# GNN layer with a residual norm: the second batch's feature products ahead of the first batch's first hop

## The diff under test

On TensorE the bias sum goes from behind the first transposition to the middle of the first features_b. The piecewise hop 1 of the first batch goes away: all features_b of the second batch and three of its four features_a tiles come first, then hop 1 in tile order as in every other batch. The fourth features_a tile stays between hop 1 and hop 2. ScalarE's queue issues the load of W1 and issues its half of the second batch's residual later; ScalarE and VectorE take their prologue work in another order, the low part of the bias goes from GpSimd to VectorE, and in the first iteration the second batch's g2 leaves earlier.

```diff
--- before.py
+++ after.py
@@ -338,8 +338,7 @@
             load_res(FIRST, range(NQ // 2))
             sp.dma_start(wv_sb[:, :, :], wv_d).then_inc(wv_loaded, 16)
             sp.dma_start(w_raw[:, :, WA:WA + D], wk_d[0]).then_inc(w0_loaded, 16)
-            for c, k in enumerate((2, 1)):
-                sp.dma_start(w_raw[:, :, c * D:(c + 1) * D], wk_d[k]).then_inc(wa_loaded, 16)
+            sp.dma_start(w_raw[:, :, 0:D], wk_d[2]).then_inc(wa_loaded, 16)
             load_a(FIRST, range(NQ // 2))
             load_res(SECOND, range(NQ // 2))
             load_x(THIRD)
@@ -408,6 +407,8 @@
                         mm = pe.matmul(ps, xl, w_high[:, dt, WA:WA + WB], start=False, stop=(dt == DT - 1))
                         if dt == DT - 1:
                             mm.then_inc(featB_done, 1)
+                    if dt == 0:
+                        sum_bias()
 
             def first_features_a(dt):
 
@@ -451,7 +452,7 @@
 
             def hop1(b, t, sources=range(NT)):
 
-                if t == 0 and b != FIRST:
+                if t == 0:
                     pe.wait_ge(g2_out, tile_of(b, NT - 1))
                 after(pe, hop_out, hop1_left(b, t) - HOP_BANKS)
                 ps = hop1_bank(b, t)
@@ -508,29 +509,27 @@
                 for _ in range(products):
                     pe.matmul(warm_ps, warm[:, 0:P], warm[:, :], start=True, stop=True)
 
-            def begin_hop1():
-
-                for j in range(NT):
-                    features_b(SECOND, j)
-                    for t in range(HOP_BANKS):
-                        hop1(FIRST, t, (j,))
+            def second_features():
+
+                for t in range(NT):
+                    features_b(SECOND, t)
+                features_a(SECOND, 0)
                 spread_si(SECOND)
-                for t in range(HOP_BANKS, NT):
-                    hop1(FIRST, t)
+                features_a(SECOND, 1)
+                features_a(SECOND, 2)
 
             def iteration(b, n=None, m=None):
-                if b != FIRST:
-                    hop1(b, 0)
-                    hop1(b, 1)
-                    if b == SECOND:
-                        spread_si(n)
-                    hop1(b, 2)
-                    hop1(b, 3)
+                hop1(b, 0)
+                hop1(b, 1)
+                if b == SECOND:
+                    spread_si(n)
+                hop1(b, 2)
+                hop1(b, 3)
                 if b == SECOND:
                     for t in range(NT):
                         features_b(FOURTH, t)
                 if n:
-                    for t in range(NT):
+                    for t in range(NT - 1 if b == FIRST else 0, NT):
                         features_a(n, t)
                 if b == LAST:
                     for sources in (range(NT // 2), range(NT // 2, NT)):
@@ -546,7 +545,6 @@
             warm_up(WARM_UPS[1])
             pe.wait_ge(ident_made, 1)
             turn_natural(FIRST)
-            sum_bias()
             warm_up(WARM_UPS[2])
             pe.wait_ge(folded_split, 1)
             first_features_b()
@@ -558,7 +556,7 @@
                 if t == 1:
                     turn_natural(SECOND)
             pe.wait_ge(ones_made, 1)
-            begin_hop1()
+            second_features()
             for b in range(B):
                 iteration(batch(b), next_to(b, 1), next_to(b, b_step(b)))
 
@@ -644,6 +642,16 @@
                 high_g1(b, 3)
                 if n:
                     exponential(n, 3)
+                if b == FIRST:
+                    high_g2(n, 0)
+                    high_g2(n, 1)
+                    high_alpha(n, 0)
+                    high_g2(n, 2)
+                    high_alpha(n, 1)
+                    high_g2(n, 3)
+                    high_alpha(n, 2)
+                    high_alpha(n, 3)
+                elif n:
                     high_alpha(n, 0)
                     if b == SECOND:
                         high_x(FIFTH, 0)
@@ -671,26 +679,27 @@
             act.preload_act_table(ACT.Exp)
             act.wait_ge(aw_spread, 1)
             act.copy(aw_row[:, :, :].rearrange("p m e -> p (m e)"), aw_ps).then_inc(aw_kept, 1)
+            act.dma_start(w_raw[:, :, D:2 * D], wk_d[1]).then_inc(wa_loaded, 16)
             for q in range(NQ // 2, NQ):
                 act.dma_start(a_blk[q * Q:(q + 1) * Q, FIRST.slot], a_d[FIRST.at, q]).then_inc(a_loaded[FIRST.slot], 16)
-            for q in range(NQ // 2, NQ):
-                act.dma_start(x_res[q * Q:(q + 1) * Q, SECOND.slot], res_d[SECOND.at, q]).then_inc(res_loaded[SECOND.slot], 16)
             high_x(FIRST, 0)
-            act.wait_ge(bk_loaded, 16)
-            act.wait_ge(ab_loaded, 16)
-            act.wait_ge(bias_dot_made, 1)
-            act.copy(bias_high[:, :], bias_rows[:, :]).then_inc(bias_high_made, 1)
             act.wait_ge(w0_loaded, 16)
             act.copy(w_high[:, 0, WA:WA + D], w_raw[:, 0, WA:WA + D]).then_inc(w0_high_made[0], 1)
             act.wait_ge(dots_made, 2 * DT)
             act.copy(w_high[:, :, WA + D:], w_raw[:, :, WA + D:]).then_inc(folded_high_made, 1)
             act.copy(w_high[:, 1, WA:WA + D], w_raw[:, 1, WA:WA + D]).then_inc(w0_high_made[1], 1)
+            act.wait_ge(bk_loaded, 16)
+            act.wait_ge(ab_loaded, 16)
+            act.wait_ge(bias_dot_made, 1)
+            act.copy(bias_high[:, :], bias_rows[:, :]).then_inc(bias_high_made, 1)
             high_x(FIRST, 1)
-            act.wait_ge(bias_summed, 1)
-            act.copy(bias_row[:, :], bias_ps).then_inc(bias_sum_kept, 1)
+            for q in range(NQ // 2, NQ):
+                act.dma_start(x_res[q * Q:(q + 1) * Q, SECOND.slot], res_d[SECOND.at, q]).then_inc(res_loaded[SECOND.slot], 16)
             act.wait_ge(wa_loaded, 2 * 16)
             for dt in range(DT):
                 act.copy(w_high[:, dt, 0:WA], w_raw[:, dt, 0:WA]).then_inc(wa_high_made, 1)
+            act.wait_ge(bias_summed, 1)
+            act.copy(bias_row[:, :], bias_ps).then_inc(bias_sum_kept, 1)
             leaky(FIRST, 0)
             exponential(FIRST, 0)
             high_g2(FIRST, 0)
@@ -698,13 +707,12 @@
             high_x(SECOND, 0)
             high_x(SECOND, 1)
             exponential(FIRST, 1)
-            high_g2(FIRST, 1)
+            for t in range(1, NT):
+                high_g2(FIRST, t)
             leaky(FIRST, 2)
             exponential(FIRST, 2)
-            high_g2(FIRST, 2)
             leaky(FIRST, 3)
             exponential(FIRST, 3)
-            high_g2(FIRST, 3)
             high_alpha(FIRST, 3)
             high_x(THIRD, 0)
             high_x(THIRD, 1)
@@ -845,6 +853,8 @@
                             low_g1(b, 3)
                 if b == LAST:
                     return
+                if b == FIRST:
+                    low_g2(n, 0)
                 make_alpha(n, 0)
                 if b == SECOND:
                     keep_xw0(FOURTH, 0)
@@ -854,11 +864,14 @@
                     keep_xw0(FOURTH, 2)
                     keep_xw0(FOURTH, 3)
                     turn_si(FOURTH)
+                if b == FIRST:
+                    low_g2(n, 1)
                 make_alpha(n, 1)
                 if x and b != SECOND:
                     turn_x(x, 0)
-                low_g2(n, 0)
-                low_g2(n, 1)
+                if b != FIRST:
+                    low_g2(n, 0)
+                    low_g2(n, 1)
                 if x and b != SECOND:
                     turn_x(x, 1)
                 low_g2(n, 2)
@@ -931,6 +944,9 @@
                               ALU.subtract).then_inc(folded_split, 1)
             dve.wait_ge(w0_split, 1)
             low_w0(1)
+            dve.wait_ge(bias_high_made, 1)
+            dve.tensor_tensor(bias_low[:, :], bias_rows[:, :], bias_high[:, :].bitcast(F32),
+                              ALU.subtract).then_inc(bias_split, 1)
             low_x(FIRST, 1)
             dve.wait_ge(wa_high_made, 1)
             dve.tensor_tensor(w_low[:, 0, 0:WA], w_raw[:, 0, 0:WA], w_high[:, 0, 0:WA].bitcast(F32),
@@ -946,22 +962,22 @@
             low_g2(FIRST, 0)
             low_x(SECOND, 0)
             low_x(SECOND, 1)
+            low_g2(FIRST, 1)
             make_alpha(FIRST, 1)
+            low_g2(FIRST, 2)
             high_alpha(FIRST, 1)
-            low_g2(FIRST, 1)
+            low_g2(FIRST, 3)
+            keep_xw0(SECOND, 0)
+            keep_xw0(SECOND, 1)
             turn_adj(FIRST, 3)
-            low_g2(FIRST, 2)
+            keep_xw0(SECOND, 2)
+            keep_xw0(SECOND, 3)
             make_alpha(FIRST, 2)
             high_alpha(FIRST, 2)
             low_alpha(FIRST, 2)
-            low_g2(FIRST, 3)
             make_alpha(FIRST, 3)
-            keep_xw0(SECOND, 0)
-            keep_xw0(SECOND, 1)
+            turn_x(THIRD, 0)
             low_alpha(FIRST, 3)
-            keep_xw0(SECOND, 2)
-            keep_xw0(SECOND, 3)
-            turn_x(THIRD, 0)
             turn_x(THIRD, 1)
             for b in range(B):
```

(3 more changed lines are left out.)

## The computation

```python
# x: (16, 512, 256), adj: (16, 512, 512), all float32
Xw = X @ Wv + bv
sj = Xw @ aw[:d, 0]
si = Xw @ aw[d:, 0]
e = leaky_relu(sj[:, None, :] + si[:, :, None] + ab[0], negative_slope=0.2)
alpha_matrix = A * exp(e)
transition = alpha_matrix / (sum(alpha_matrix, axis=-1, keepdims=True) + 1e-12)
H = 0; Xk = X
for k in range(3):                      # Wk: (3, 256, 256), bk: (3, 256)
    H = H + Xk @ Wk[k] + bk[k]
    Xk = einsum('bij,bjd->bid', transition, Xk)
x = layernorm(X + relu(H))
```

## Baseline

| | before |
|---|---|
| median of 3 runs | 341.3 us (339.38 to 341.47) |
| profiled execution | 340.75 us, span 338.9 us |
| TensorE (PE) busy | 329.7 us, 97% of the span, 2345 matmuls |
| VectorE (DVE), ScalarE (ACT), GpSimd (POOL) busy | 268.4, 255.9, 244.1 us |
| chain that ended last | PE 95%, DVE 2% |
| granted clock | 0.996 |

### One profiled run, no edit

The page is one execution under the profiler, slowest core; times in us unless marked ns, Lnnn a source line. Parts: engine busy times, 40 slices in busy tenths (PEclk is TensorE's granted clock), DMA queues, the critical chain, the costliest instruction groups (busy, mean ns, idle before and its releaser), DMA issues.

```text
span 338.9 us, 6862 instructions
## 1 busy us (share of the span) xinstructions
PE 329.7 (97%) x2345; PEld 308.9 (91%) x2345; DVE 268.4 (79%) x691; ACT 255.9 (76%) x604; POOL 244.1 (72%) x279
## 2 busy tenths in 40 slices
PE   8998999999999999999999999999999999999992
PEld 5897998999989899998999999899999989999991
DVE  5699888897877879787987868778897968777675
ACT  4377848878796987969698796969789695979741
POOL 4235977969787795968779596877959684777722
PEclk9999999999999999999999999999999999999998
DMA  7995829526656572766667266655526463222204
GB/s 207 262 219 122 176 74 180 138 90 156 188 125 174 143 168 86 167 168 126 159 151 179 79 163 174 127 159 150 129 66 153 126 124 95 95 64 62 64 1 124
DMA packets 85050, 45.83 MB, mean 135 GB/s; under 512 B 33299, under 2 KB 83223, under 8 KB 85016
## 3 DMA queue, kind: packets, MB, share of 16 engines
q1 hardware_dynamic: 82998, 44.09, 53.9%
q10 hardware_dynamic: 1954, 1.31, 1.3%
q0 software_dynamic: 64, 0.00, 0.0%
HBM read 36.97 MB, written 8.42 MB: 134 GB/s over the span
## 4 chain that ended last, share of the span: by engine, by line
PE 95%; DVE 2%; POOL 0%; issue 0%; POOLq 0%; ACT 0%; DVEq 0%
PE feat_ps L385 13%; PE feat_ps L383 13%; PE feat_ps L384 13%; PE hop_ps L463 9%; PE hop_ps L465 9%; PE hop_ps L464 9%; PE hop_ps L483 8%; PE hop_ps L480 8%; PE hop_ps L479 8%; PE feat_ps L509 1%; PE hop_ps L438 1%; DVE h L807 1%; DVE y L817 0%; DVE stats L824 0%; PE feat_ps L406 0%
## 5 line engine op out<-in xcount | busy, mean ns | idle before, releaser
L994 POOL TENSOR_TENSOR alpha_low<-expo,alpha_high 128x512 fp32r<-128x512 f32 x62 | 82.8, 1356 | 6.4 <-DVE alpha_high L774 6.4
L383 PE MATMUL feat_ps<-w_high,xt_high 128*128 128x512 f32 (+1 forms) x246 | 83.7, 340 | 0.0
L384 PE MATMUL feat_ps<-w_low,xt_high 128*128 128x512 f32 (+1 forms) x246 | 83.6, 340 | 0.0
L385 PE MATMUL feat_ps<-w_high,xt_low 128*128 128x512 f32 (+1 forms) x246 | 83.5, 340 | 0.0
L463 PE MATMUL hop_ps<-g_high,alpha_high 128*128 128x258 f32 x256 | 72.8, 284 | 1.0 <-DVE g L794 1.0
L465 PE MATMUL hop_ps<-g_high,alpha_low 128*128 128x258 f32 x256 | 72.3, 282 | 0.0
L981 POOL TENSOR_TENSOR g_low<-g,g_high 128x256 fp32r<-128x256 f32 x60 | 51.8, 863 | 27.8 <-ACT g_high L614 27.5
L464 PE MATMUL hop_ps<-g_low,alpha_high 128*128 128x256 f32 x256 | 71.8, 280 | 0.0
L483 PE MATMUL hop_ps<-g_low,alpha_high 128*128 128x256 f32 x240 | 67.1, 279 | 0.0
L480 PE MATMUL hop_ps<-g_high,alpha_low 128*128 128x256 f32 x240 | 67.1, 279 | 0.0
L479 PE MATMUL hop_ps<-g_high,alpha_high 128*128 128x256 f32 x240 | 67.0, 279 | 0.0
(11 more groups left out here) (108 smaller groups left out, 699.6 us busy)
## 6 DMA issues: line engine op xcount, KB each, us to landing
a_blk<-in_adj_dram SPq DMA_DIRECT2D x62, 256.0 KB, 4.5
x_res<-in_x_dram SPq DMA_DIRECT2D x60, 128.0 KB, 2.5
out_dram<-y SPq DMA_DIRECT2D x60, 128.0 KB, 2.5
x_blk<-in_x_dram SPq DMA_DIRECT2D x56, 128.0 KB, 3.6
si_row<-si_nodes SPq DMA_DIRECT2D x13, 256.0 KB, 3.6
w_raw<-in_L_gnn_Wk_dram SPq DMA_DIRECT2D x3, 256.0 KB, 4.5
x_res<-in_x_dram ACTq DMA_DIRECT2D x4, 128.0 KB, 4.8
a_blk<-in_adj_dram ACTq DMA_DIRECT2D x2, 256.0 KB, 6.8
```

Source lines behind the costliest of these rows:

```text
L383: pe.matmul(ps, xh, w_high[:, dt, c0:c1], start=(dt == 0), stop=False)
L384: pe.matmul(ps, xh, w_low[:, dt, c0:c1], start=False, stop=False)
L385: mm = pe.matmul(ps, xl, w_high[:, dt, c0:c1], start=False, stop=(dt == DT - 1))
L994: pool.tensor_tensor(alpha_low[:, n.slot, j, :], expo[:, j, :], alpha_high[:, n.slot, j, :].bitcast(F32), ALU.subtract).then_inc(alpha_spl ...
```

## A guess before measuring

TensorE, busy for 97% of the span, was taken as the bound. Gains of 0.8 us (earlier features) and 0.98 us (bank wait), 1.8 us in sum, less 0.3 us for waits, took 341.3 to 339.8 us, range 338.0 to 341.7 us.

## Measured

Change in run time: +0.43%.

The change made the kernel slower by a little: 342.93 us median (340.52 to 345.45) against 341.38 us (339.16 to 341.97), ratio 1.0043 with a 95% interval of 1.0026 to 1.0061. The profiled execution took 343.3 us, against 340.75 us before. TensorE is as busy as before (331.1 us, 97% of the span); the chain that ended last has new links at the start.

The account below looks back on a forecast made before the run.

Parts of the forecast that it names:

- W1 costs "a few tenths": Prologue, casts of W1 and W2: W1 landing a microsecond later loses a few tenths; 0.3 us taken off for such waits.
- The strongest counter case: W1 or residual late, TensorE idle some 3 us around 14 to 18 us, clock falls: about 345 us, chance 0.06.
- The bias row: Prologue, ScalarE: kept behind the casts of W1 and W2, so a late W1 loses a few tenths.
- The 0.98 us of the bank wait: Fourth hop 1 tile: with hop 1 in tile order a bank is free in time, so the 0.98 us wait goes.
- the g1 low part between hop 1 and hop 2: Hop 2 wants the last one near 36.4 us; made at 36.15 us in the profile before, it just fits.
- The early start of the features: Prologue: without the bias matmuls ahead, first features_b starts near 9.0 us instead of 10.28 us, winning 0.8 us.
- The sum of 1.5 us: Whole kernel: 1.8 us of gains from early start and bank wait, less 0.3 us for new waits.

## Looking back

### Why the prediction was wrong

The prediction was 339.8 us, 338.0 to 341.7 us, most likely a little faster. The measured time is 342.93 us and the ratio 1.0043 (1.0026 to 1.0061): slower. The main cause is the load of W1, one of the layer's weight matrices, on ScalarE's queue. With that load alone put back on SyncE's queue, and all else of the change kept, the kernel took 339.98 us at a ratio of 0.9949 (0.9929 to 0.9969).

**The step that failed: W1 costs "a few tenths".** The prediction saw that the casts of W1 and W2 had waited for their load until 10.90 us, allowed for a microsecond more by the other queue, and took 0.3 us off for all such waits. The load is now issued at 4.74 us instead of 3.9 us, behind the first adjacency load of SyncE's queue, which it stood ahead of before, and takes 7.7 us to land instead of 7.0 us, while the rows of this stretch show the DMA engines at a share of 1.2. It lands at 12.4 us. The casts, the low part of W1 and W2 on VectorE and the first xw0 (the first features taken out of their PSUM bank) follow in order, each queued behind the one before, and TensorE stands idle for 1.68 us, up to 14.37 us. How much the late load costs with the clock up is shown by the run with 7 products on zeros in that gap: the second batch's features start 1.97 us later than with W1 put back (21.91 and 19.94 us), and the median is 2.2 us higher (342.17 and 339.98 us). With W1 issued on ScalarE's queue 2.5 us earlier, the one profiled execution had no wait there, yet the median was 342.8 us (ratio 1.0038); so why ScalarE's queue costs as much from an early place stays open. The strongest counter case named exactly this load, but gave it a wait of 3 us and, with everything slower than +1%, 6 chances in 100; the case between, a wait of 1 to 2 us, had no price.

**Why the same late load hurt only here.** Taking the first features forward from 10.28 to 8.63 us brings TensorE to W1's first user at 12.7 us instead of 13.9 us. W1 became the limit because what stood in front of it was taken away as well as because it came later. In the kernel before, with W1 on ScalarE's queue and the second batch's residual issued later, the casts started at 12.30 us as well, no wait was listed, and the ratio was 1.0009 (0.9985 to 1.0033). An early start and a late operand belong in one sum, and the prediction had them in two sentences. With W1 put back, the first features_a starts at 12.60 us, against 13.92 us in the kernel before, so TensorE gets there 1.3 us earlier.

**The clock.** In the profiled execution the granted clock was 0.50, the 1.2 GHz level, from 16.1 to 19.5 us, after the idle 1.68 us; with 7 products on zeros in the gap it stayed at 1.00 and the stretch up to the second batch's features took 1.5 us less. But with the bias row kept earlier TensorE idled 2.63 us, the clock stayed at 1.00, and the time was the same 342.93 us; and the zeros brought the median only to 342.17 us, ratio 1.0035. So the fall is one execution's share of the loss and not shown to be the steady one. The mean granted clock of all 22 executions of the changed kernel is on record: 0.985 to 0.988 in three of them, the profiled one among them, all of 343.3 us or more, but 0.996 in the slowest of all, 345.45 us. The Trainium skill, "TensorE: Matmul & The Clock Gate", section "What's actually happening", says that the moment of a change depends on where in the gate's own rhythm the work lands and varies from run to run; two traces with an idle time of 1.68 and 2.63 us, one with the fall and one without, fit, though the page speaks there of when a change comes and not of whether such an idle time brings one.

**The bias row.** The prediction named the copy of the bias row, which the change puts behind the casts of W1 and W2 on ScalarE, as the way in which a late W1 would act. That was wrong as well: with the copy put ahead of the casts nothing changed (ratio 1.0039), since VectorE makes the low part of W1 and W2 before the first xw0, and so waits for the same load.

**The 0.98 us of the bank wait.** The prediction booked this wait of the fourth hop 1 tile as won, since hop 1 in tile order finds a bank free. The term was right about the wait and wrong about its worth. The wait for a bank is gone, and from the second batch's first features_b to the first batch's hop 2 TensorE takes 14.66 us instead of 15.88 us. The next stretch, to the second batch's hop 1, takes 9.36 us instead of 8.53 us, with 0.32 us of new waiting in it, and 0.38 us more follows in that hop 1. So the 1.22 us won are lost again. The profiled time less the start of the second batch's features is 319.83 to 319.86 us in the three kernels with the old order and 319.94 to 320.10 us in the five with the new one. The new order behind that point therefore wins nothing; it costs about 0.2 us. The timelines of VectorE and GpSimd in the changed kernel show where it goes:

```profile
39.55 0.42 DVE L769 TENSOR_TENSOR g_low<-feat_ps,g_high 128x256 fp32r<-128x256 f32 x1 [1.56 <-ACT xw L582]
39.89 1.16 DVE L777 TENSOR_TENSOR expo<-at,expo 128x512 f32<-128x512 f32 x1
...
41.78 1.36 POOL L1010 TENSOR_TENSOR alpha_low<-expo,alpha_high 128x512 fp32r<-128x512 f32 x1 [1.28 <-ACT alpha_high L606]
```

VectorE now stands 1.56 us in front of the second batch's first g2 low part, with the alpha product queued behind it. GpSimd, which had no gap between its alpha steps before, gets the second batch's first high alpha 1.28 us late, and TensorE waits for the low alphas at 48.85 us. The prediction checked the g1 low part between hop 1 and hop 2 and stopped there. That this order is the reason is read from the traces; no run put it back alone.

**What held, and the luck in it.** The early start of the features was forecast to be worth 0.8 us, and with W1 put back the second batch's features start at 19.94 us instead of 20.91 us, 0.97 us earlier. The size holds, but not its parts. The first features start 1.83 us earlier (8.45 us) and not 1.3 us, since their last operand is ready earlier too. The bias sum inside them takes 0.52 us where 0.4 us were put. Their 24 products take 3.03 us without it, 0.61 us less than the 3.64 us before: the products of 258 columns start 0.22 us apart at first and 0.12 us apart later, and this slow pace ends near 8.7 us there, but at 12.0 us in the kernel before; no term of the prediction had this. Against it, TensorE gives up 0.60 us in front of the first features_a, still waiting for W1, and 0.35 us on the way from there to the second batch's features. All five profiles with the new order have left the slow pace by 9.6 us and the three with the old order at 12.0 us or later; why was not tested. The sum of 1.5 us fits the 1.5 us by which that kernel's median lies under that of the kernel before (339.98 and 341.49 us), but this too is partly luck: its profiled execution is only 0.7 us faster, just the 0.97 us less the 0.2 us. The kernel before spreads from 339.21 to 342.88 us in the same session and this one from 339.52 to 340.04 us in 6 runs. Seven of the 29 executions of the kernel before took under 339.9 us, so at its best it is as fast; the difference of the medians is made by its slower executions, which were not traced.

### What to carry to other kernels

When a change lets the bound engine start earlier, price every operand of the next stage against its new arrival, and above all the loads: what 1.3 us of later arrival had hidden is then the limit. A load moved to another queue is not faster by that; ask what is issued ahead of it, and what the issuing engine can't do meanwhile. And a wait that is taken off the bound engine is worth only what the next waits of its feeders leave: follow the order of the helper engines for one more batch before booking it.

### What the runs showed of the hardware

- A list of loads issued by ScalarE held its next cast up: with five issues in a row instead of four, the last four took 3.31 us instead of 1.90 us, the added one 0.63 us, and the cast came 2.06 us later (8.64 instead of 6.58 us). The Trainium skill, "DMA: Bandwidth & Descriptors", section "Issuing engines are not separate DMA queues", says that loads from all issuing engines run on the same DMA engines and interleave, and that issuing from several engines saves only the time of the issue. The time to landing of W1 fits: 7.0 us on SyncE's queue, 7.7 us on ScalarE's, both while the share of the DMA engines was above 1. Here the issue itself was not cheap on an engine that also computes.
- The same load landed at different times in executions of nearly the same program: the casts of W1 and W2 began at 12.30, 12.45, 12.52, 12.63 and 13.85 us in five kernels that issue it at 4.6 to 4.7 us. In all eight profiled executions the time behind the prologue is the same within 0.3 us, so in them nearly the whole difference is made before the second batch's first features, in the first 19.9 to 23.2 us.
- The listed granted clock can be 1.00 where TensorE is still at the slower pace: in the kernel before the products of 258 columns start 0.22 us apart up to 12.0 us with 1.00 listed, just as they do from 11.68 to 14.5 us in the kernel before with W1 on ScalarE's queue, where 0.50 is listed. The distance of the starts shows it, 0.22 against 0.12 us.
